# Attention on one core: where a score row and the turns of operands and maxima stand in TensorE's order

### What does this kernel compute?

```python
P = sigmoid(p) * key_len
Z = sigmoid(z) * key_len
G = -(j[None, None, None, :] - P[..., None]) ** 2 * 2.0 / Z[..., None] ** 2
scores = einsum('bhqd,bhkd->bhqk', q, k) / sqrt(D) + G
probs = softmax(scores, axis=-1)
ctx = einsum('bhqk,bhkd->bhqd', probs, v)
```

### Which lines change?

One score row of every step in which a context is turned (`% 8 == 2`) goes from behind the second score step of that step to a place between the two parts of the values, and the program emits the events up to that place there. The four turns of operands and the turn of the maxima get numbers greater by 0.1, so that none has the number of the second row of a pair.

```diff
                 if k in steps:
-                    out.append((lo + k + (0.1, 0.2, 0.6, 0.7)[r], "X", v, ((2, 3, 0, 1)[r], k // 2, k % 2)))
+                    late = 0.52 if (lo + k) % 8 == 2 else 0.6
+                    out.append((lo + k + (0.1, 0.2, late, 0.7)[r], "X", v, ((2, 3, 0, 1)[r], k // 2, k % 2)))
...
-            return [(at + 3.2 + 1.5 * i, "QQKK"[i], v, i % 2) for i in range(4)]
+            return [(at + 3.3 + 1.5 * i, "QQKK"[i], v, i % 2) for i in range(4)]
...
-            return [(STEPS * v - LEAD + 1.2, "M", v, None)]
+            return [(STEPS * v - LEAD + 1.3, "M", v, None)]
...
                     events_to(k + 0.5)
                     if (k - 2) % 8 == 0:
                         values_half(b, k - 2, 0, first)
+                        events_to(k + 0.55)
                     values_half(b, k - 2, 1, first)
```

### Where does the old version spend its time?

One profiled execution on the slowest core, in us unless ns is written; L12 is line 12 of the kernel. 1 busy time (PEld: TensorE's weight loads), 2 busy tenths in 40 slices (PEclk: granted clock), 3 DMA queues, 4 the chain that ended last, 5 costly groups with the idle time before them and its releaser, 6 DMA issues. The chain is left out here.

```text
span 1588.9 us, 29970 instructions
## 1 busy us (share of the span) xinstructions
PE 1330.2 (84%) x9571; PEld 756.7 (48%) x9571; DVE 1113.6 (70%) x2833; ACT 797.9 (50%) x1106; POOL 393.4 (25%) x534
## 2 busy tenths in 40 slices
PE   3779999999999899999999758308659869989994
PEld 2344444444444344444443435207626547877883
DVE  3559898898898788888993268873327754666555
ACT  1110777777777677777778634001114534234441
POOL 0131110011111011111000222057612242767542
PEclk9875899899999999999999988655579989989997
DMA  2000111111011111011111001528362000122243
GB/s 69 0 0 1 52 52 52 52 52 52 2 52 52 53 52 52 5 49 52 52 52 52 13 27 53 169 44 173 86 240 78 1 2 11 45 69 79 67 121 121
DMA packets 65451, 91.77 MB, mean 58 GB/s; under 512 B 11380, under 2 KB 44386, under 8 KB 65307
## 3 DMA queue, kind: packets, MB, share of 16 engines
q1 hardware_dynamic: 58203, 76.88, 14.5%
q0 software_dynamic: 7104, 13.02, 3.5%
HBM read 42.45 MB, written 49.51 MB: 58 GB/s over the span
## 5 line engine op out<-in xcount | busy, mean ns | idle before, releaser
L711 DVE TENSOR_REDUCE mx<-psum 128x1 f32<-128x512 f32 x1024 | 630.5, 682 | 85.2 <-PE psum L559 83.9
L666 ACT ACTIVATE probs<-psum 128x1024 f32<-128x1024 f32 x512 | 519.2, 1026 | 172.0 <-PE psum L583 166.0
L559 PE MATMUL psum<-akT,aqT 32*128 32x512 f32 x1024 | 397.1, 533 | 12.6 <-DVE mx L711 7.8
L599 PE MATMUL psum<-probs,vaug 128*32 128x256 f32 x4096 | 335.4, 407 | 0.1
L583 PE MATMUL psum<-aqT,akT 32*128 32x512 f32 x1024 | 263.8, 510 | 8.4 <-issue 4.3
L559 PEld LDWEIGHTS psum<-akT,aqT 32*128 32x128 f32 x1024 | 177.4, 194 | 74.7 <-DVE mx L711 54.8
L583 PEld LDWEIGHTS psum<-aqT,akT 32*128 32x128 f32 x1024 | 98.1, 188 | 219.2 <-issue 163.5
L301 POOL TENSOR_TENSOR scaled<-qkv,qscale 128x256 f32<-128x256 f32 x16 | 9.9, 617 | 584.0 <-ACT akT L651 583.9
L599 PEld LDWEIGHTS psum<-probs,vaug 128*32 128x32 f32 x4096 | 86.3, 110 | 127.1 <-issue 73.6
L1991 POOL DMA_INDIRECT pair_rows<-yo,dest x78 | 77.7, 996 | 60.7 <-DVE dest L2484 46.3
L1982 POOL DMA_INDIRECT slot_rows<-slotrows,slot x64 | 62.3, 973 | 30.6 <-issue 22.5
(11 more groups left out here) (327 smaller groups left out, 2022.8 us busy)
## 6 DMA issues: line engine op xcount, KB each, us to landing
slot_rows<-pads SPq DMA_DIRECT2D x32, 585.0 KB, 4.1
pick_rows<-zeros SPq DMA_DIRECT2D x48, 256.0 KB, 2.1
yk<-pick_rows SPq DMA_DIRECT2D x8, 1536.0 KB, 7.8
xg<-slot_rows SPq DMA_DIRECT2D x78, 65.0 KB
token_rows<-xrow SPq DMA_DIRECT2D x8, 512.0 KB, 2.9
XO<-pair_rows SPq DMA_DIRECT2D x8, 512.0 KB, 5.1
w1b<-in_w1T SPq DMA_DIRECT2D x8, 352.0 KB, 6.0
w1b<-in_w3T SPq DMA_DIRECT2D x8, 352.0 KB, 7.5
```

The lines of the kernel that those rows point to most:

```text
L559: last = e.matmul(bank[:], qT[u % NG][r, i * P:(i + 1) * P], kT[u % NG][r, c * 512:(c + 1) * 512], start=True, stop=True)
L599: last = e.matmul(ctxp[h * R:(h + 1) * R, q], vaug[g][:, kt, h, :], probs[:, (2 * k + h // 2) % SLOTS, h % 2, q], start=(kt == 0 and part ...
L666: a.activation(probs[:, n % SLOTS, :, :], scores[:, n % 2, :, :], ACT.Exp)\
L711: dve.reduce_max(mx[:, h, i, c:c + 1], bank[:], X_AXIS).then_inc(tp_free, 1)
```

### How long did it take before?

| | |
|---|---|
| median of 3 runs | 1590.74 us (1585.92 to 1606.82) |
| profiled execution's own time | 1590.74 us |
| its span | 1588.9 us |
| TensorE matmuls, busy in the span | 1330.2 us (84%) |
| VectorE, busy | 1113.6 us (70%) |
| ScalarE, busy | 797.9 us (50%) |
| score rows (L559) | 1024 |
| reductions of them on VectorE (L711) | 1024, 630.5 us |
| exponentials (L666) | 512, 519.2 us |
| turns of operands (L570) | 256 transposes, 64 turns of four |
| turns of contexts (L552) | 128 transposes, 32 turns of four |

### Faster or slower?

Run time went up by 1.0%.

| | before | after |
|---|---|---|
| median, 12 executions each | 1589.12 us (1578.18 to 1619.47) | 1614.13 us (1591.46 to 1643.0) |
| ratio after to before, 95% interval | | 1.0104 (1.0065 to 1.0142) |
| profiled execution's own time, its span | 1590.74 us, 1588.9 us | 1617.59 us, 1615.8 us |
| mean granted clock of the profiled execution | 0.871 | 0.858 |

The change made the kernel slower, by 1.0% by the ratio and by 1.6% between the medians. The ratio compares only the executions within 1.5% of their kernel's fastest (8 of before, 6 of after), and the profiled execution of after isn't one of them, so its stretches are compared with those of before only where both had the full clock.

What follows compares the result with a forecast made beforehand. TensorE's order was taken to set the attention's time, with VectorE close behind. Gains of 16 and 2 us less a 3 us loss made 15 us off 1590.7: 1576 us, between 1561 and 1594.

Steps and rivals of the forecast that it cites:

- The turns behind both rows: Attention half steps with an operand turn: the second row overlaps too, 0.4 us less in each of some 40, 16 us gained.
- the bank: The bank a turn takes, with VectorE's 1.23 us per half step, limits the counted gain to 0.4 us per half step.
- The turns of the maxima: Some 15 turns of maxima put behind both rows may give 2 us; their transfer makes the next group wait anyway.
- The row: A row between the value parts at each of 32 contexts delays ScalarE's scores: 0.1 us loss each, 3 us in all.
- VectorE's idle half microsecond: Where a context is turned, VectorE idles 0.50 us during 16 value products; a row between the parts ends this.
- The strongest way to end slower: VectorE's pace and the held bank cancel the overlap, each context costs 0.42 us, 13 us in all: 1604 us; no separate chance.

### Why was the prediction wrong?

The prediction said 1576 us, between 1561 and 1594; the kernel got slower, to a median of 1614 us (1.0% by the ratio, 1.6% between the medians).

The main cause is the score row that was put between the two parts of the values. There it runs alone, and the score step behind it starts 1.56 us after the values began instead of 1.00 us; the stretch from one context's turn to the next, where it holds no turns of operands, grew by 0.33 us at the full clock (22.52 against 22.19). With this row moved and the turns left as they were, the kernel took 1619 us, 2.0% more than before; with the turns moved and the row left, 1591.5 us against 1591.2. With the second score step and a second row put into the same gap, so that they share TensorE's time, it took 1579 us, 0.8% less than before.

- **The turns behind both rows, forecast to gain 16 us: nothing.** This step failed. Each of some 40 half steps with a turn (a half step is one score step and what follows it up to the next) was to shrink from 2.01 us by 0.4. With the turns alone moved, the four in a stretch took 2.15, 1.95, 1.96 and 1.96 us, and the stretch 23.12 us instead of 23.15. The three banks are taken in turn, so that a turn behind both rows takes the bank of the last row but two, and has to wait until VectorE has reduced it: in the full change the trace shows a load ahead of a turn idling 0.41 us until a reduction ended, and that turn starting 0.91 us after the score step instead of 0.43. What the overlap saves, this wait takes. The prediction named the bank, but priced it at almost nothing. With VectorE reducing half of each row the same move took the half step from 2.02 to 1.62 us and the stretch from 21.61 to 19.70 us: the mechanism was right, and VectorE's pace was what ate it.
- **This could have been read beforehand.** In the trace of the kernel before, the first group of a sequence has its turns behind both rows already. Its stretch takes 23.12 us, with half steps of 2.14, 1.96, 1.95 and 1.96 us (from 355.56); one with the turns between takes 23.15 us. The prediction used this group to count how many turns would move, and didn't look at how long it took.
- **The turns of the maxima, forecast at 2 us: no gain seen.** With the turns alone moved, a stretch with a turn of maxima and none of operands took 22.17 us, as against 22.19.
- **The row, forecast to cost 0.1 us per context: mis-sized.** TensorE loses 0.56 us: the 0.42 us that were forecast for a row alone, and 0.14 us for breaking the run of values in two (0.57 + 0.57 us as against 1.00). VectorE's idle half microsecond was counted as giving most of it back. It gave little: with the row alone moved, stretches grew by 0.56 and 0.36 us. VectorE's idle time moved one row on (0.35 us), and ScalarE's grew from 1.43 to 1.99 us.
- **The two parts together.** In a stretch with turns the full change costs only 0.11 us, not 0.56. With the turns alone, the first turn behind a context waited for VectorE, and its half step took 2.15 us (451.09 to 453.24); with the row moved as well, TensorE comes later, finds the bank free, and the half step takes 1.59 us (457.22 to 458.81). So the lateness is made up where TensorE would have waited anyway. Seen from the other side, beside the moved row the turns are worth 0.45 us a stretch (23.26 us against 23.71 with the row alone moved), most of it in this one half step. In a stretch without turns there is nothing to make it up, and 0.33 us stay. About 16 times 0.33 and 15 times 0.11 us make 7 us; at one and the same mean clock the executions differ by 5.6 us.
- **The clock, which the sum had no term for.** The executions of after that the ratio compares average 12.8 us more than 21 such ones of before (1602.7 against 1589.9 us), and only 5.6 us of that are left at an equal clock. The rest goes with the mean granted clock, 0.869 as against 0.876; over all executions with a clock on record it is 0.860 (12) as against 0.872 (26). Both kernels with a row alone lie low (0.869 and 0.864), the other three between 0.872 and 0.876. That the row lowers the clock is read from these means, from as few as four executions; how it would do so was not shown.

The strongest way to end slower was told nearly as it came: the pace of VectorE and the bank give back what the overlap saves, and each context pays for a row alone. Its 1604 us lay outside the range that was stated. That its 13 us for the rows are so near the 12.8 us above is partly luck: the rows cost some 7 us at the full clock, and the rest went with the clock, which it did not name.

The Trainium skill (TensorE: Matmul & The Clock Gate, section Why this matters for your kernels) says that matmuls of few rows run concurrently when each lies in a row group of its own. The traces agree: a score step of two heads and two rows of two other heads took 0.43 us together, and one row alone 0.42 us.

### What carries over to other kernels?

A piece that an engine does for nothing in the shadow of another costs its full time where it stands alone; move the piece that it shares the time with along with it. Where buffers are taken in a ring, a new order changes which earlier user each piece waits for: write out the ring around the moved piece, and add the slow reader's time, before counting an overlap as gained. And look in the trace of before for a place that already has the order you want to make: here it stood there, with its time.

### What was not expected of the hardware?

The granted clock stayed at its lower level (1.2 of 2.4 GHz) while TensorE had hardly a gap: in one stretch of after (723.51 to 754.56 us) the engine was busy for 30.68 of 31.05 us at a clock of 0.50 throughout, and the stretch took 31.05 us instead of 22.52. Just before it fell, TensorE's weight loads had idled 0.42 and 0.49 us around the last row ahead of a context's turn, and its matmuls 0.17 us, waits that other stretches have at the full clock.

With VectorE's reductions cut to half, the score step at the border of two groups waits for the maxima's transfer. With the turns between the rows it waited 0.80 to 0.95 us, and no fall of the clock followed such a wait. With the turns behind both rows it waited 1.31 to 1.41 us in 7 of the 14 stretches without turns; in each of them the clock fell soon after, and the stretch took some 1.4 us more. Where the clock held, such a stretch kept its length, though its wait was longer too (19.34 us with a wait of 1.22, against 19.31 with 0.83). So making TensorE's order shorter gave part of the gain back as a lower clock; by what rule it fell was not shown.
